# Stacking copies in two halves of heads, later gathers, and one transpose per group of maxima

### What is the reference?

```python
h = one_hot(x, 8000) @ weight                      # ids beyond the table give zeros
q, k, v = split(layernorm(h) @ W_qkv.T)            # 16 heads of 16
q, k = rope(q), rope(k)
scores = where(causal, q @ k.T / sqrt(16), -inf)
h = h + (softmax(scores) @ v) @ W_o.T
n = layernorm(h)
chosen = argmax(n @ gate_w, axis=-1)
h = h + n + (n @ expert_w[chosen].T)
```

### Which lines change?

The heads are laid out so that heads 0 to 7 of every pair of the head's dimension lie on partitions 0 to 63 and heads 8 to 15 on 64 to 127 (weights and rotary tables are permuted to suit). Each stacking copy is issued as two copies of half the heads, on a semaphore of its own half; groups 0 and 1 need the first half, groups 2 and 3 the second. In the start phase the first half's copies are shared between the queues of SyncE and ScalarE. A group's maxima are laid out as 48 rows, so one transpose replaces four, ScalarE copies 48x128 instead of 12x512, and the DMA spreads them again. The four causal products of the units with i = 0 become one of 512 columns, issued ahead of the scores. Embedding rows are gathered at units 24 to 28 instead of 0 to 4, for one sequence further ahead; a third gather is added to the start.

```diff
-        stacked = signal("stacked", 16 * 4 * len(TERMS))
+        stacked = [signal(f"stacked_half{x}", 16 * 4 * len(TERMS)) for x in range(2)]
...
-        def stack(engine, f, part, t):
+        def stack(engine, f, half, part, t, only=slice(None)):
...
-            for n, term in enumerate(TERMS):
-                if term[t] == part:
-                    for eo in range(2):
-                        r = 2 * n + eo
-                        engine.dma_start(dst[r:TROWS:TROWS // PAIRS, :, :], parts[:, part, t, eo, :])\
-                            .then_inc(stacked.sem, 16)
+            heads = slice(half * HEADS // 2, (half + 1) * HEADS // 2)
+            rows = [(2 * n + eo, eo) for n, term in enumerate(TERMS) if term[t] == part for eo in range(2)]
+            for r, eo in rows[only]:
+                engine.dma_start(dst[r:TROWS:TROWS // PAIRS, heads, :],
+                                 parts[half * P // 2:(half + 1) * P // 2, part, t, eo, :])\
+                    .then_inc(stacked[half].sem, 16)
...
             def max_rows(s, g):
                 sp.wait_ge(mt_rdy.sem, mt_rdy.at(s, g + 1))
-                sp.dma_start(qs[s.parity][TROWS:TROWS + MROWS, g * GROUP:(g + 1) * GROUP, :],
+                sp.dma_start(qs[s.parity][TROWS:TROWS + MROWS, g * GROUP:(g + 1) * GROUP, :]
+                             .rearrange("a h (i n) -> a (h i) n", n=P),
                              mrow[:, g % 2, :]).then_inc(m_in[g % 2].sem, 16)
             def start(s):
                 f = s.plus(1)
                 sp.dma_start(wo[:], w_o).then_inc(consts2.sem, 16)
+                stack(sp, f, 0, 0, 0, slice(4, 6))
+                stack(sp, f, 0, 0, 1)
+                stack(sp, f, 0, 1, 0)
+                stack(sp, f, 0, 2, 1)
                 for part in range(3):
-                    stack(sp, f, part, 0)
+                    stack(sp, f, 1, part, 0)
                 max_rows(f, 0)
...
-                    stack(sp, f, 0, 0)
-                    stack(sp, f, 1, 0)
-                    stack(sp, f, 0, 1)
+                    stack(sp, f, 0, 0, 0)
+                    stack(sp, f, 0, 1, 0)
+                    stack(sp, f, 0, 0, 1)
                 max_rows(s, 2)
...
-                    stack(sp, f, 2, 0)
-                    stack(sp, f, 1, 1)
-                    stack(sp, f, 2, 1)
+                    stack(sp, f, 0, 2, 0)
+                    stack(sp, f, 0, 1, 1)
+                    stack(sp, f, 0, 2, 1)
+                    stack(sp, f, 1, 0, 0)
                 max_rows(s, 3)
                 if not last:
+                    for part, t in ((1, 0), (2, 0), (0, 1), (1, 1), (2, 1)):
+                        stack(sp, f, 1, part, t)
                     max_rows(f, 0)
...
-                for m in (f, n):
+                for m in (f, n, n.plus(1)):
                     gather_start(m)
...
-                        if t == 0 and n.c < B:
-                            gather_start(n)
-                        if 1 <= t < 1 + T and n.c < B:
-                            gather(n, t - 1)
+                        if t == 24 and n.c + 1 < B:
+                            gather_start(n.plus(1))
+                        if 25 <= t < 25 + T and n.c + 1 < B:
+                            gather(n.plus(1), t - 25)
...
-                for t in range(2):
-                    high_part(f, t)
-                for t in range(2):
-                    middle_part(f, t)
-                for part in range(3):
-                    stack(act, f, part, 1)
+                high_part(f, 0)
+                stack(act, f, 0, 0, 0, slice(0, 4))
+                high_part(f, 1)
+                middle_part(f, 0)
+                middle_part(f, 1)
+                stack(act, f, 0, 1, 1)
+                stack(act, f, 0, 2, 0)
                 v_half(s, 0)
                 v_half(s, 1)
+                for part in range(3):
+                    stack(act, f, 1, part, 1)
...
-                for i in range(T):
-                    mm = pe.transpose(view[:, i * P:(i + 1) * P],
-                                      mparts[:, g % 2, i, :, :].rearrange("p a h -> p (a h)"), idb[:, :])
-                mm.then_inc(mt_ps.sem, 1)
+                pe.transpose(ps[0:MROWS * T * GROUP, bank, 0:P // 2].bitcast(BF16),
+                             mparts[:, g % 2, :, :, :].rearrange("p a h i -> p (a h i)"),
+                             idb[:, :]).then_inc(mt_ps.sem, 1)
...
-                if at == 0:
-                    pe.wait_ge(stacked.sem, stacked.at(s, stacked.per))
+                if k == 0 and g % 2 == 0:
+                    pe.wait_ge(stacked[g // 2].sem, stacked[g // 2].at(s, stacked[g // 2].per))
...
-                    pe.matmul(ps[:, bank, x_ * w:(x_ + 1) * w], q[0:TROWS, hd, i * P:(i + 1) * P],
-                              kk[0:TROWS, hd, 0:w], start=True, stop=False)
-                    mm = pe.matmul(ps[:, bank, (x_ + 1) * w - P:(x_ + 1) * w], idb[:, :],
-                                   causal[:, :], start=False, stop=True)
+                    if i == 0 and x_ == 0:
+                        pe.matmul(ps[:, bank, 0:n * P], idb[:, :], causal[:, :].unsqueeze(1).to_broadcast([P, n, P]),
+                                  start=True, stop=False)
+                    mm = pe.matmul(ps[:, bank, x_ * w:(x_ + 1) * w], q[0:TROWS, hd, i * P:(i + 1) * P],
+                                   kk[0:TROWS, hd, 0:w], start=i > 0, stop=i == 0 and x_ == n - 1)
+                    if i > 0:
+                        mm = pe.matmul(ps[:, bank, (x_ + 1) * w - P:(x_ + 1) * w], idb[:, :],
+                                       causal[:, :], start=False, stop=True)
```

More of the change, by code:

```diff
@@ L153, in tower @@
                 for p in range(2)]
[L156 to L159, removed]
+        negm = sb("negm", [P, 2, GROUP, T])
+        mrest = sb("mrest", [P, 2, GROUP, T])
+        mparts = sb("mparts", [P, 2, MROWS, GROUP, T], BF16)
+        mrow = sb("mrow", [MROWS * T * GROUP, 2, P], BF16)
         probs = sb("probs", [P, RING, 512])
@@ L540, in high_part @@
                 act.wait_ge(roped.sem, roped.at(f, 2 * t + 2))
-                if stacked.due(f, 0):
-                    act.wait_ge(stacked.sem, stacked.at(f, 0))
+                for half in stacked:
+                    if half.due(f, 0):
+                        act.wait_ge(half.sem, half.at(f, 0))
                 copy(parts[:, 0, t, :, :], qk[:, t, :, :], high)
@@ L553, in max_row @@
                     act.wait_ge(used.sem, used.at(s, 16 * (g // 2)))
-                copy(mrow[:, g % 2, :], ps[0:MROWS * GROUP, bank, 0:S // 2].bitcast(BF16), mt_rdy)
+                copy(mrow[:, g % 2, :], ps[0:MROWS * T * GROUP, bank, 0:P // 2].bitcast(BF16), mt_rdy)
             def exp_unit(s, g, k):
@@ L730, in maximum @@
                 nc.vector.tensor_reduce(
-                    negm[:, g % 2, i, h0:h0 + n],
+                    negm[:, g % 2, h0:h0 + n, i],
                     ps[:, S1B + at % 3, 0:n * (i + 1) * P].rearrange("p (h w) -> p h w", h=n),
@@ L739, in split_max @@
                 m, r, q = negm[:, g % 2, :, :], mrest[:, g % 2, :, :], mparts[:, g % 2, :, :, :]
-                nc.vector.tensor_copy(q[:, :, 0, :], m).then_inc(m_step.sem, 1)
+                nc.vector.tensor_copy(q[:, 0, :, :], m).then_inc(m_step.sem, 1)
                 dve.wait_ge(m_step.sem, m_step.at(s, 3 * g + 1))
-                nc.vector.tensor_tensor(r, m, q[:, :, 0, :], ALU.subtract).then_inc(m_step.sem, 1)
+                nc.vector.tensor_tensor(r, m, q[:, 0, :, :], ALU.subtract).then_inc(m_step.sem, 1)
                 dve.wait_ge(m_step.sem, m_step.at(s, 3 * g + 2))
-                nc.vector.tensor_copy(q[:, :, 1, :], r).then_inc(m_step.sem, 1)
+                nc.vector.tensor_copy(q[:, 1, :, :], r).then_inc(m_step.sem, 1)
                 dve.wait_ge(m_step.sem, m_step.at(s, 3 * g + 3))
-                nc.vector.tensor_tensor(q[:, :, 2, :], r, q[:, :, 1, :], ALU.subtract).then_inc(m_rdy.sem, 1)
+                nc.vector.tensor_tensor(q[:, 2, :, :], r, q[:, 1, :, :], ALU.subtract).then_inc(m_rdy.sem, 1)
             def divide(s, g, bank):
@@ L1040, in turn_max @@
                 pe.wait_ge(m_rdy.sem, m_rdy.at(s, g + 1))
-                view = ps[0:MROWS * GROUP, bank, 0:S // 2].bitcast(BF16)
-                for i in range(T):
-                    mm = pe.transpose(view[:, i * P:(i + 1) * P],
-                                      mparts[:, g % 2, i, :, :].rearrange("p a h -> p (a h)"), idb[:, :])
-                mm.then_inc(mt_ps.sem, 1)
+                pe.transpose(ps[0:MROWS * T * GROUP, bank, 0:P // 2].bitcast(BF16),
+                             mparts[:, g % 2, :, :, :].rearrange("p a h i -> p (a h i)"),
+                             idb[:, :]).then_inc(mt_ps.sem, 1)
             def turn_out(s, g, bank):
@@ L1368 @@
     wqkv = np.asarray(L0_attn_W_qkv)
-    w_qk = np.stack([wqkv[t * D:(t + 1) * D].reshape(HEADS, PAIRS, 2, D)[:, :, eo].transpose(1, 0, 2).reshape(P, D)
```

(4 more changed lines are left out.)

### What did one profiled run look like?

One profiled execution on the slowest core, in us unless ns is written; L12 is line 12 of the kernel. 1 busy time (PEld: TensorE's weight loads), 2 busy tenths in 40 slices (PEclk: granted clock), 3 DMA queues, 4 the chain that ended last, 5 costly groups with the idle time before them and its releaser, 6 DMA issues.

```text
span 645.5 us, 12249 instructions
## 1 busy us (share of the span) xinstructions
PE 542.6 (84%) x3872; PEld 308.2 (48%) x3873; DVE 442.8 (69%) x1172; ACT 297.3 (46%) x553; POOL 328.9 (51%) x534
## 2 busy tenths in 40 slices
PE   0724879798998899899988998899989998886882
PEld 0312435344553555355545554455556453574661
DVE  3483878768987897689778967896778774454221
ACT  0020365447464654475555645564656555221220
POOL 4200484468347923882587258724752523337563
PEclk9975999799999998999998989898999998599997
DMA  4042332004101510141114011501240390277880
GB/s 126 8 134 61 140 121 79 1 10 138 62 22 56 162 37 35 57 152 34 67 49 157 4 67 48 159 3 68 67 132 2 100 118 3 85 238 232 249 249 19
DMA packets 45211, 57.32 MB, mean 89 GB/s; under 512 B 5713, under 2 KB 35952, under 8 KB 45016
## 3 DMA queue, kind: packets, MB, share of 16 engines
q1 hardware_dynamic: 37502, 40.94, 22.5%
q0 software_dynamic: 6016, 14.05, 5.9%
q10 hardware_dynamic: 1632, 1.57, 0.8%
HBM read 18.76 MB, written 16.07 MB: 54 GB/s over the span
## 4 chain that ended last, share of the span: by engine, by line
PE 50%; POOL 13%; issue 10%; DVE 9%; DMA 7%; ACT 3%; SPq 3%; ACTq 2%; POOLq 1%; DVEq 0%
PE ps L1103 10%; PE ps L1084 8%; PE ps L1067 7%; PE ps L1033 6%; POOL emb L412 3%; PE ps L1300 3%; DMA ks<-parts 3%; POOL routed_rows L456 3%; PE ps L1069 3%; SPq L293 3%; PE ps L1025 2%; PE ps L1050 2%; PE ps L1016 2%; DVE negm L730 2%; POOL probs L439 2%
## 5 line engine op out<-in xcount | busy, mean ns | idle before, releaser
L730 DVE TENSOR_REDUCE negm<-ps 128x1 f32<-128x384 f32 (+3 forms) x352 | 218.6, 636 | 85.6 <-PE ps L1069 84.2
L566 ACT ACTIVATE probs<-ps 128x512 f32<-128x512 f32 (+1 forms) x352 | 190.6, 556 | 150.2 <-PE ps L1084 127.8
L439 POOL TENSOR_SCALAR_AFFINE_SELECT probs<-probs 128x128 f32<-128x128 f32 (+2 forms) x352 | 120.8, 349 | 247.6 <-ACT probs L566 245.2
L1067 PE MATMUL ps<-ks,qs 96*128 96x384 bf16 (+3 forms) x512 | 142.1, 311 | 23.7 <-DMA ks<-parts 21.0
L1084 PE MATMUL ps<-qs,ks 99*128 99x256 bf16 (+3 forms) x512 | 130.7, 308 | 8.5 <-ACT probs L566 8.2
L1103 PE MATMUL ps<-probs,vbuf 128*32 128x512 f32 (+3 forms) x1024 | 103.7, 481 | 1.2 <-POOL probs L439 1.2
L1069 PE MATMUL ps<-causal,idb 128*128 128x128 bf16 x512 | 102.3, 225 | 0.0
L1084 PEld LDWEIGHTS ps<-qs,ks 99*128 99x128 bf16 x512 | 47.2, 100 | 79.0 <-issue 33.8
L1067 PEld LDWEIGHTS ps<-ks,qs 96*128 96x128 bf16 x512 | 50.7, 99 | 62.5 <-issue 36.0
L1025 PE MATMUL ps<-xnT,wqk 128*128 128x512 f32 x128 | 70.7, 646 | 2.7 <-DVE qk L723 2.0
L523 ACT ACTIVATE xnT<-ps 128x256 f32<-128x256 f32 (+1 forms) x56 | 24.9, 446 | 83.0 <-PE ps L1292 51.8
(11 more groups left out here) (95 smaller groups left out, 672.6 us busy)
## 6 DMA issues: line engine op xcount, KB each, us to landing
qs<-parts SPq DMA_DIRECT2D x96, 128.0 KB
ks<-parts SPq DMA_DIRECT2D x84, 128.0 KB
vbuf<-routed_rows SPq DMA_DIRECT2D x40, 258.0 KB, 3.5
routed_rows<-pad SPq DMA_DIRECT2D x9, 258.0 KB, 6.8
we<-in_w_exp SPq DMA_DIRECT2D x1, 2048.0 KB, 7.9
ks<-parts ACTq DMA_DIRECT2D x12, 128.0 KB
out<-probs,vbuf POOLq DMA_INDIRECT x40, 3.6
wqk<-in_w_qk SPq DMA_DIRECT2D x1, 512.0 KB, 3.7
```

Of the source, the lines that this page charges most:

```text
L439: nc.gpsimd.affine_select(out=v, in_=v, compare_op=ALU.is_ge, fill=zero, base=0, pattern=[[0, U2[k][2]], [1, P]], channel_multiplier=-1).t ...
L566: nc.scalar.activation(probs[:, n % RING, 0:w], ps[:, S2B + n % 2, 0:w], ACT.Exp, scale=HEAD_DIM ** -0.5).then_inc(exped.sem, 1)
L730: nc.vector.tensor_reduce(negm[:, g % 2, i, h0:h0 + n], ps[:, S1B + at % 3, 0:n * (i + 1) * P].rearrange("p (h w) -> p h w", h=n), AX.X, A ...
L1067: pe.matmul(ps[:, bank, x_ * w:(x_ + 1) * w], q[0:TROWS, hd, i * P:(i + 1) * P], kk[0:TROWS, hd, 0:w], start=True, stop=False)
```

### How fast was the old version?

| what | value |
| --- | --- |
| time, median of 3 (lowest to highest) | 643.6 us (637.93 to 643.65) |
| profiled execution: time, span | 647.6 us, 645.5 us |
| TensorE clock granted, mean | 0.933 |
| PE busy, of the span | 542.6 us (84%) |
| DVE / ACT / POOL busy | 442.8 / 297.3 / 328.9 us |
| 0 to 50 us: PE / DVE busy | 16.12 / 25.58 us |
| 178 to 242 us: PE / DVE / ACT / POOL busy | 59.70 / 52.85 / 36.75 / 38.50 us |
| PE waits for the copies ks<-parts | 21.0 us in 4 waits, longest 20.0 us |
| PE waits at the transposes of maxima (for VectorE) | 17.4 us in 10 waits, longest 2.5 us |
| ACT copies of the transposed maxima | 32 of 0.587 us |

### Faster or slower?

New time over old: 0.9712, so faster.

The changed kernel takes 624.56 us (median of 4, 621.97 to 625.68) against 642.9 us, a ratio of 0.9712 with a 95% interval of 0.9654 to 0.977: 18.3 us faster. In a later series with more rounds the same kernel took 620.35 us against 642.77 us, a ratio of 0.9656 (0.9606 to 0.9706), 22.4 us faster. The 4 us between the two medians of one kernel are the limit of what whole times can tell here.

What follows compares the result with a forecast made beforehand. At the start TensorE waits for all 24 stacking copies; in steady stretches TensorE itself is the limit, VectorE next. 643.6 - 9 (start) - 5 (transposes) = 629.6 us, 8 times in 10 between 621 and 638.

Steps and rivals of the forecast that it cites:

- Start, 9 us: Before the first score: needing only the copies of heads 0 to 7 brings it to 48 us, about 9 us off.
- The gathers: Embedding gathers on GpSimd: moving them shifts work from one place to another, off the path, worth nothing.
- The transposes, 5 us: Groups of maxima on TensorE: one transpose for four saves 0.2 us times 32 groups, about 6 us, 5 counted.
- The merged product: Causal product on TensorE: merged, it has the same columns, so worth nothing.
- The way to the other side: SyncE's 6 further issues delay each fourth row of maxima by 3.7 us, 26 us lost, 655 us; slower 0.05.

### Why the direction and size were nearly right, and one step wrong

**The main cause of the measured 18.3 us** is two waits of about equal size that went away: TensorE's wait at the start for the copies of the first sequence, and, in each steady sequence, its wait for exponentials that stood behind a late rotation sum. Saved matmuls come third. With the first scores again waiting for both halves the kernel took 632.88 us instead of 624.56 (8.3 us); with the gathers back at units 0 to 4 it took 634.32 us (9.8 us), and the late gathers alone brought the kernel before from 642.43 to 634.35 us (8.1 us); with the matmuls as before it took 625.09 us beside 620.35 (4.7 us). The three add up to 21 to 23 us, and two series of the change gave 18.3 and 22.4 us. The first two differences are taken from the first series of the change; taken from the second they would be 4 us larger, so their sizes rest on the traces, which give 8.2 us for the start and about 9.6 us for the gathers.

**Start, 9 us: right in mechanism, sized from a wrong rate.** The prediction said that the first score would come at 48 us, because 14 copies of half size pass the critical queue at 88 GB/s. TensorE's wait ended at 49.39 us instead of 57.46 and the first score started at 49.77 us; the first row of maxima went out at 58.19 us instead of 66.74. But it was mostly the issuing that set the pace, and not the queue's rate. Two of SyncE's 14 issues came early, at 33.28 us. The other twelve began one after another from 37.60 to 45.45 us. The first six took 0.61 us each, the least that such an issue takes anywhere in the trace, and the next five 0.66 to 0.84 us; what stretched those is not shown. The last copy landed 3.81 us after its issue began. A copy of 64 KB took 0.613 us to issue, as long as one of 128 KB before. The rate of 88 GB/s had itself been read from a wrong place: the last of ScalarE's issues begins at 50.02 us and does not end there, and the twelve take 12.2 us and not 10.5. That the forecast of 48 us came within 2 us is in part luck. The start as a whole, up to the first copy of maxima, was 8.2 us shorter. The Trainium skill ("DMA: Bandwidth & Descriptors", section "Issuing engines are not separate DMA queues") says that issuing on several engines saves only the sequencer's time to initiate, "which is usually small relative to the DMA itself". For one copy the trace agrees: 0.7 us of the 3.81. For a batch it does not help, since the issues of one engine stand one behind the other while the copies overlap: eleven of them are 7.85 us of the path. The halving pays because of what the first score no longer waits for: it needs 24 half copies, 14 from SyncE and 10 from ScalarE, and the other 24 are issued behind them. With all 48 needed, TensorE's wait ended at 56.26 us, in an execution whose copies could begin 1.6 us earlier than in the change.

**The gathers, "from one place to another, off the path: nothing": wrong, and the largest error.** GpSimd is busy for 51% of the span, so its work looked free. But at units 0 to 4 its gathers, about 5 us of issues and clearing, stood directly ahead of the two rotation sums of the next sequence. The sums ended late, ScalarE waited for them up to 3.1 us (14.2 us in 7 waits) in front of its exponentials, and TensorE, which was busy for 93% of the stretch, ran out of work for up to 2.0 us (7.0 us in 5 waits between 123 and 499 us). With the gathers at units 24 to 28 nobody waits for what GpSimd does then: in the changed kernel a sequence with gathers took 58.96 us and one without 58.95 us. At a granted clock of 1.00 a sequence took 61.64 us before and 59.51 us with the late gathers alone; put back into the changed kernel, they raised it from 58.96 to 61.06 us. Nearly all of the 2.1 us is idle time of TensorE. In the stretch of before from 185 to 247 us, 1.5 us was the wait for exponentials and 0.4 us a longer wait for VectorE's maxima, 2.1 us where the changed kernel has 1.7. A sequence that gathers nothing took 60.48 and 60.43 us in the two kernels. Both signs were in the profile of before: 14.2 us of ScalarE waiting for GpSimd's sums, and TensorE's wait of 8.2 us for exponentials, up to 2.0 at a time. The prediction had neither in its sum.

**The transposes, 5 us: right, with one price too low.** The prediction took 0.08 us for each transpose, a quarter of the 0.32 us that four hold TensorE, reckoned a saving of 0.2 us per group, 6 us in all, and counted 5 us because some groups stand in a wait for the maxima. Measured at clock 1.00 the single transpose is worth 0.50 us per sequence of four groups, 0.12 us per group, and with the merged causal product 0.56, which is 4.5 us in all; beside each other the two kernels differed by 4.7 us. The price that was too low is that of the transpose that is left: at four places of one sequence it holds TensorE 0.15 to 0.17 us (238.33, 256.37, 269.03 and 283.83 us), twice the 0.08, so about 0.15 us per group is saved. The waits for the maxima took nothing from it that can be seen: at the one place of the four with such a wait it is 1.66 us long with four transposes and with one. The last 0.03 us per group are not accounted for. The Trainium skill ("TensorE: Matmul & The Clock Gate", section "Back-to-back issue gap") gives an isolated 128-column matmul a gap of N/2.4 + 2.5 ns, 56 ns, and 81 ns each in a stream in which every matmul has its load of weights. The trace of before has such a stream of bfloat16 matmuls, and they start 0.05 to 0.06 us apart (199.01, 199.07, 199.13 us): it agrees with the 56 ns and not with the 81. The merged product saved 0.06 us per sequence; "nothing" was right.

**The way to the other side, further issues ahead of the fourth row of maxima, did not open.** SyncE's doubled copies were paid from its slack: it waited 242.4 us for rows of maxima before and 107.6 us after, and a sequence at full clock is no longer than the gathers and the matmuls explain (59.52 us with the half copies and late gathers, 59.51 us with whole copies and late gathers).

**The sum.** 9 + 5 + 0 = 14 us was forecast and about 8 + 4.5 + 9 was there. The direction rested on terms that held; what is missing is a term left out. The range of 621 to 638 us held the first series, 624.56 us, and just missed the second, 620.35 us: that so large a term could be left out and the time still lie in the range is owed to the width of the range and to the series.

The 18.3 us of the first series lie 3 us below that sum of 21.5 us and the 22.4 us of the second 1 us above it; that is the scatter between series, and the exact share of each part in one whole time stays open to that extent.

### What carries over to other kernels?

Before work on a half-idle engine is called free, look at what stands behind it in that engine's order, and who waits for that: an engine with a 51% share delayed one that was busy for 93% of the stretch, through a third that works in order. Slack is a matter of place in the sequence, and a wait for that engine in the profile shows where there is none. Where a first result waits for a batch of copies, count the issues that it needs; splitting helps when fewer issues stand ahead of it. Where all are needed it only doubles the number of issues: here that made the start 0.8 us longer and not shorter.

### What was unexpected of the hardware?

A DMA copy of 64 KB over 64 partitions took as long to issue on SyncE (612 ns at least, 613 in the median) as one of 128 KB over 128 partitions (612 and 613). Half the size meant twice the issuing time for the same bytes.

The granted clock differs between executions of one kernel by more than a small change is worth. After the wait of 12.3 us for the first copies TensorE came back at clock 0.50, the 1.2 GHz level, in both profiled executions of the change. Afterwards they went apart. The stretches of the first execution, then of the second (same columns as above):

```profile
49.00:52.00 3.00, 2.61 (x16) 1.90 (x17) 1.56 (x3) 0.00 (x0) 0.00 (x0) 0.50 0.52 170
...
57.89:66.50 8.61, 7.19 (x24) 3.41 (x25) 3.95 (x8) 2.15 (x5) 0.28 (x1) 0.60 0.68 245
```

```profile
48.50:52.00 3.50, 3.29 (x18) 2.11 (x19) 2.24 (x4) 0.00 (x0) 0.00 (x0) 0.50 0.53 174
...
57.22:66.00 8.78, 7.36 (x35) 3.53 (x36) 6.46 (x12) 3.35 (x7) 0.87 (x3) 1.00 0.67 238
...
57.22:112.16 54.94, 46.62 (x315) 22.93 (x316) 44.85 (x96) 29.15 (x54) 35.69 (x55) 0.97 0.34 100
```

From 52 us to the first copy of maxima TensorE worked with small gaps in both, busy for 84% and 89% of the time; the mean clock was 0.93 in the first and 0.77 in the second, so the first had risen earlier. Then the first was down to 0.60 in the mean of the next 8.6 us and the second was at 1.00, and the first sequence took 58.34 us against 54.94: 3.4 us with the same instructions. What decides between the two was not tried.
